# Reordering the seam between attention and expert feed-forward in a gated cross-attention kernel, with nine more filler matmuls

**Profile.** The page is one execution under the profiler, slowest core; times in us unless marked ns, Lnnn a source line. Parts: engine busy times, 40 slices in busy tenths (PEclk is TensorE's granted clock), DMA queues, the critical chain, the costliest instruction groups (busy, mean ns, idle before and its releaser), DMA issues.

```text
span 302.6 us, 7807 instructions
## 1 busy us (share of the span) xinstructions
PE 277.3 (92%) x2512; PEld 248.0 (82%) x2512; DVE 197.6 (65%) x670; ACT 166.1 (55%) x444; POOL 141.2 (47%) x266
## 2 busy tenths in 40 slices
PE   6899999999999999979877999999999999999950
PEld 3568897888888888868667998999888899889950
DVE  3579589999999999887858855654355433343530
ACT  3333566777767777655662744876438245534530
POOL 2435247778777765433564152485213433314230
PEclk9799999999999999997897999999999999999995
DMA  6999995110104555551150031321111122110320
GB/s 143 283 296 375 374 382 186 50 38 35 37 36 157 169 201 159 192 161 52 41 173 37 10 99 56 106 61 56 55 55 38 52 57 57 56 54 24 88 72 4
DMA packets 19855, 34.63 MB, mean 114 GB/s; under 512 B 2518, under 2 KB 14612, under 8 KB 19801
## 3 DMA queue, kind: packets, MB, share of 16 engines
q1 hardware_dynamic: 15513, 21.28, 22.0%
q0 software_dynamic: 4144, 12.62, 13.5%
q10 hardware_dynamic: 144, 0.07, 0.1%
HBM read 27.60 MB, written 6.75 MB: 114 GB/s over the span
## 4 chain that ended last, share of the span: by engine, by line
PE 79%; DVE 8%; issue 4%; DMA 2%; POOL 2%; ACT 1%; SPq 1%; DVEq 1%; ACTq 0%; POOLq 0%
PE pS L1816 21%; PE pB L1890 15%; PE pB L1592 11%; PE pB L1612 6%; PE pT L1502 6%; PE pA L1502 4%; PE pS L1546 3%; PE pA L1525 2%; PE pT L1525 2%; DMA cst<-in_consts_dram 2%; PE pT L1622 2%; DVE mx L908 1%; PE pS L1497 1%; PE pT L1861 1%; PE pT L1841 1%
## 5 line engine op out<-in xcount | busy, mean ns | idle before, releaser
L1816 PE MATMUL pS<-znf,W1c 128*128 128x128 f32 x576 | 72.7, 281 | 4.7 <-DVE ticks L1267 3.0
L1816 PEld LDWEIGHTS pS<-znf,W1c 128*128 128x128 f32 x576 | 68.5, 195 | 7.8 <-issue 5.7
L1890 PE MATMUL pB<-W2p,hT 128*128 128x256 f32 x408 | 53.5, 285 | 0.4 <-POOL W2p L443 0.4
L1890 PEld LDWEIGHTS pB<-W2p,hT 128*128 128x128 f32 x408 | 49.6, 189 | 2.0 <-issue 1.2
L1279 DVE TENSOR_SCALAR hA<-pS,b1s 128x128 f32<-128x128 f32 x72 | 20.3, 344 | 46.0 <-PE pS L1816 43.2
L437 POOL DMA_INDIRECT out_dram<-yo,idxs x17 | 17.8, 1046 | 68.7 <-DVE yo L1307 57.9
L751 ACT ACTIVATE hA<-pS,b1s 128x128 f32<-128x128 f32 x72 | 20.6, 368 | 42.9 <-PE pS L1816 39.2
L1592 PEld LDWEIGHTS pB<-VB,PT 128*128 128x128 f32 (+1 forms) x320 | 38.1, 192 | 4.7 <-issue 4.7
L1592 PE MATMUL pB<-VB,PT 128*128 128x51 f32 (+1 forms) x320 | 39.7, 272 | 2.0 <-DVE xs L938 1.5
L613 ACT ACTIVATE Pb<-Pb 128x616 f32<-128x616 f32 x32 | 22.9, 717 | 20.7 <-DVE Pb L916 20.5
L420 POOL DMA_INDIRECT zin<-rows_dram,idxg x21 | 21.3, 1015 | 16.9 <-issue 11.2
(11 more groups left out here) (271 smaller groups left out, 501.1 us busy)
## 6 DMA issues: line engine op xcount, KB each, us to landing
W1s<-in_L_ffn_W_dram SPq DMA_DIRECT2D x8, 1024.0 KB, 10.3
W2s<-in_L_ffn_W_dram SPq DMA_DIRECT2D x8, 1024.0 KB, 11.4
rows_dram<-pay POOLq DMA_DIRECT2D x16, 260.0 KB, 2.8
xs<-in_x_dram SPq DMA_DIRECT2D x3, 512.0 KB, 7.4
W2s<-in_sel_dram SPq DMA_DIRECT2D x1, 385.0 KB
zin<-rows_dram,idxg POOLq DMA_INDIRECT x21, 3.5
out_dram<-yo,idxs POOLq DMA_INDIRECT x17
W1s<-in_L_xattn_wk_dram SPq DMA_DIRECT2D x1, 256.0 KB, 3.2
```

What stands on the lines that cost most here:

```text
L1816: t = e.matmul(pS[:, 2 * (s % 2) + n, 128 * c:128 * c + 128], W1c[k][n][:, 128 * c:128 * c + 128], znf[s % 2][:, 128 * k:128 * k + 128], s ...
L1890: t = e.matmul(o, hT[s % 2][a][:, 128 * c:128 * c + 128], W2p[b_][c // 2][:, D * (c % 2):D * (c % 2) + D], start=False, stop=(c == 7 and a ...
```

**Starting point.**

| what | value |
|---|---|
| median of three runs | 306.64 us (304.52 to 306.95) |
| profiled execution, its own time / its span | 304.52 us / 302.6 us |
| granted TensorE clock over the span | 0.965 of full speed |
| busy share of TensorE / VectorE / ScalarE / GpSimd | 92% / 65% / 55% / 47% |
| TensorE busy and granted clock, 145 to 150 us | 3.83 of 5.00 us, 0.86 |
| the same, 150 to 155 us | 4.04 of 5.00 us, 0.80 |
| the same, 155 to 160 us | 2.99 of 5.00 us, 1.00 |
| the same, 160 to 165 us | 4.00 of 5.00 us, 0.72 |
| the same, 165 to 170 us | 5.00 of 5.00 us, 0.94 |

**Reference program.**

```python
x = x + tanh(g_xattn) * attention(layernorm(x), ctx)      # 16 heads of 16, 77 keys
xt = layernorm(x)                                          # 2048 x 256
p = softmax(xt @ Wr + br)                                  # 8 experts
gate, idx = max(p), argmax(p)
xn = layernorm(xt) * ln_g + ln_b
h = relu(xn @ W1[idx] + b1[idx])                           # 256 -> 1024
x = x + tanh(g_ffn) * gate * (h @ W2[idx] + b2[idx])       # 1024 -> 256
```

**Modification.** It alters the order of calls at the seam on four engines and gives TensorE three `warm` calls of 3, 3 and 8 matmuls where it had one of 5. Nothing that is computed changes. The first block is GpSimd's list, the second ScalarE's, the third and fourth VectorE's, the last TensorE's.

```diff
-WARM = (6, 3, 4, 5)
+WARM = (6, 3, 4, 8)
@@ GpSimd
             rstd2(y)
             gather(1)
+            rstd2(z)
             gather(2)
-            rstd2(z)
             store_row(y - 1)
@@ ScalarE
             W1_copy(0, 0, 1)
+            gate_exp(y - 1)
             W1_copy(0, 1, 1)
-            gate_exp(y - 1)
             z_row(y)
+            W2_high(0, 0)
             gate_exp(y)
-            W2_high(0, 0)
+            x2_row(z)
+            W2_high(0, 1)
             e.wait_ge(g["dve_lnb"], 1)
             layer_in(0)
-            x2_row(z)
-            W2_high(0, 1)
+            z_row(z)
             layer_in(1)
-            z_row(z)
             gate_exp(z)
@@ VectorE
+            first_values()
             e.wait_ge(g["pool_iota"], 1)
...
             resid(y)
             for _ in early:
                 pass
-            first_values()
             stats2(y)
@@
             norm(z)
-            together(router(y - 1))
-            logits(y)
-            together(router(y))
             e.tensor_scalar(empE, idsE[:, 2, :], 0.5, 8192.0, ALU.is_lt, ALU.mult).then_inc(g["dve_own"], 1)
...
             e.tensor_tensor(idxs[:, 0:KA], empE, idtE, ALU.add).then_inc(g["dve_idxs"], 1)
+            together(router(y - 1))
             resid(z)
             stats2(z)
             gate(y - 1)
+            logits(y)
+            together(router(y))
             gate(y)
             e.wait_ge(g["pe_b1"], 1)
...
+            logits(z)
+            together(router(z), rank(1))
+            gate(z)
             e.wait_ge(g["dve_slot"], 1)
             regs(0)
             for x_ in range(E):
                 e.wait_ge(d_W[x_], 32)
-            logits(z)
-            together(router(z), rank(1))
             W2_low(0, 0)
             W2_low(0, 1)
-            gate(z)
             regs(1)
             W1_copies(1)
@@ TensorE
-            attend(z, range(8))
+            attend(z, range(4))
             first_ids()
-            attend(z, range(8, NC))
+            attend(z, range(4, NC))
             counts(0)
+            warm(WARM[1], pS[:, 3, :])
             transpose_O(z)
+            warm(WARM[1], pS[:, 3, :])
             project(z)
+            ranks(1)
+            counts(1)
+            warm(WARM[3], pS[:, 3, :])
             first_bias()
-            warm(WARM[3], pS[:, 3, :])
             transpose_z(0)
             hidden(0, 0)
             transpose_z(1)
-            ranks(1)
-            counts(1)
             hidden(0, 1)
```

**After the run.** The edit cost 1.4% of the run time.

| | before | after |
|---|---|---|
| median | 306.64 us (304.52 to 312.26, 9 runs) | 310.2 us (308.88 to 312.66, 9 runs) |
| ratio, 95% interval | | 1.0142 (1.0096 to 1.0188) |
| profiled execution, its own time / its span | 304.52 us / 302.6 us | 310.29 us / 308.4 us |
| granted clock over the span | 0.965 | 0.97 |
| TensorE busy and granted clock, 145 to 150 us | 3.83 of 5.00, 0.86 | 5.00 of 5.00, 0.67 |

The change makes the kernel 1.42% slower, about 4.4 us. The ratio is that of the means, 306.15 and 310.51 us, without one run before the change (312.26 us) that fell in a slower state of the chip, so it is not quite the quotient of the medians. The two profiled executions lie 5.8 us apart, since the one before the change was the fastest of its nine, and 5.5 us of that is there when `hidden(1, 0)` starts: at 161.00 us before, at 166.54 us after.

What follows compares the result with a forecast made beforehand. TensorE was taken to bound the kernel, held at the change by VectorE's list. The tick came out 2.7 us later, taken as 2.3 us for partly full-clock warms: 306.64 + 2.3 = 308.9 us, range 305.0 to 311.5.

Steps and rivals of the forecast that it cites:

- VectorE's tick: Signal from VectorE's list that hidden(1, 0) waits for: at 160.79 us before, forecast at about 163.5 us, 2.7 us later.
- TensorE would idle at the ranking of tiles 11 to 14: At ranks(1), in-order TensorE waits nearly 3 us for router(y)'s one-hot, ready about 152.0 us behind resid(z).
- the residual of z at "149.4": resid(z) in VectorE's list, 150.26 us before, was to come perhaps 0.9 us sooner, as ids, norm(z) and project(z) move up.
- the eight filler matmuls would stand in series behind that wait: Eight warms on TensorE after ranks(1), ahead of first_bias and slot 0: 3.3 us, until about 155.6 us.
- The allowance of 0.4 us: Delay taken as 2.3 us instead of 2.7 us, since the warms may run partly at the full clock.
- the gate of z ahead of W2_low: gate(z) on VectorE needs an exponential that sits behind layer_in(1) on ScalarE, forecast done at 160.0 us.
- the price of W2_low, "1.29 us": W2_low in VectorE's list, on the tick's path: 1.29 us, the time it took before the change.
- The way to "not slower": Warms keep the upper clock, tick near 160.8 us, hidden(1, 0) and successor 2.05 instead of 2.63 us each: 305.5 us.
- The likeliest case: Whole kernel's time within 1% of before, chance 0.52; slower by over 1% had 0.38, faster by over 1% 0.10.

**Why the prediction was right in direction and short in size.**

The main cause of the measured outcome (1.0142 of the time before, about 4.4 us slower) is one move in VectorE's list: the routing of tile y was put behind the residual of tile z, which waits for TensorE's projection of z, while TensorE's list was made to want that routing right behind the same projection. With the routing alone put back ahead of the residual, everything else as changed, the kernel took 306.69 us against 306.72 us before, ratio 1.0003 (0.9965 to 1.0040).

Point by point:

- That the end moves with the start of slot 1's first matmuls, which wait for VectorE's tick, held: this start moved by 5.5 us and the span of the profiled execution by 5.8 us.
- That TensorE would idle at the ranking of tiles 11 to 14, until VectorE had the one-hot rows of tile y's routing, held in kind: nearly 3 us forecast, 2.64 us in the profile.
- The first step that failed is the residual of z at "149.4", which starts this chain. It came at 150.79 us, 1.4 us later. The forecast had let the six new filler matmuls ahead of the projection cost next to nothing; in the profiled execution the two calls of three took 1.28 and 1.49 us at the lower clock level. With the routing put back they took 0.81 us each at the upper level, and the projection was done 8.14 us after the start of the one of tile y; 149.4 us would have been 8.1 us after it.
- That the eight filler matmuls would stand in series behind that wait held, 3.3 us forecast, 3.46 us measured. The forecast left undecided whether they run at the lower or the upper clock level. In two traces with the wait of 2.64 us ahead of them the eight took 3.46 and 3.53 us, in three with at most 0.42 us ahead of them 1.89 us. The allowance of 0.4 us, from 2.7 to 2.3 us, for a partly full clock was therefore not due. A page of the Trainium skill, "TensorE: Matmul & The Clock Gate", section "What's actually happening", puts it that the default state is the throttled one and activity releases it; for the fillers the trace agrees, with 0.43 us each (3.46 by 8) behind the idle time and 0.24 us (1.89 by 8) without it. But a wait didn't always bring the lower level: with the eight fillers dropped, the sixteen matmuls behind a later wait of 3.48 us took 2.02 us.
- That the gate of z ahead of W2_low would make VectorE wait for an exponential behind slot 1's input on ScalarE held: a wait of 1.91 us, the exponential done at 161.9 us where 160.0 us was forecast.
- The second step that failed is the price of W2_low, "1.29 us", carried over from a place where it ran alone. In the changed kernel it took 2.37 us, 1.08 us more. The early gate also releases GpSimd's store of the row block and, behind it, GpSimd's own half of the W2 work, so both engines work on W2 at once: VectorE's second piece took 1762 ns instead of 693 ns or less, GpSimd's two pieces 1416 and 1722 ns instead of 1266 to 1295 ns. All four kernels with the early gate show it (2.36 to 2.40 us), all four with the late gate don't (1.29 us).
- The tick came at 166.31 us and not at 163.5 us. Of these 2.8 us, 1.4 us are the later projection, 1.1 us W2_low, and about 0.5 us came in between the residual and the exponential, in the ranking, the fillers and the work between them and slot 0; the issue time ahead of W2_low and the tick came out some 0.2 us shorter than forecast.
- The way to "not slower" (fillers at the upper level, tick where it was) is not what happened in the change, but it is a real regime: TensorE's new list alone, with the routing early, took 306.17 us against 307.3 us, ratio 0.9949 (0.9919 to 0.9979).
- The likeliest case was put within 1%, the measured ratio of 1.0142 lies beyond that, at the chance of 0.38. The median of 310.2 us lies 1.3 us from the forecast of 308.9 us, closer than the mechanism does: the tick was forecast 2.7 us later than before and came 5.5 us later in the profiled executions. That closeness is in part luck.

TensorE's list was not the culprit by itself, nor were the fillers. With that list put back and the other three as changed the kernel still took 311.17 us against 307.3 us (1.0121). The late routing then held up ScalarE, whose exponential for it waited 1.55 us ahead of slot 0's input, and TensorE stood 1.97 us for that input instead of 0.96 us; the early gate and the long W2_low came on top. With the eight fillers dropped the kernel took 309.47 us (1.0059): of their 3.3 us, 2.17 us came back as slower matmuls in slot 0.

What the gate's place costs in time is less sure than that it costs: put back alone it took hidden(1, 0) 2.2 us forward and the ratio to 1.0087 (1.0043 to 1.0131); put back beside the routing, 1.7 us forward and 0.9974 (0.9931 to 1.0017), intervals that overlap with those of the kernels they are set against. So the 1.0003 with the routing alone put back probably has two things in it that cancel, the gain of TensorE's list and the cost of the early gate. No run had the changed places of VectorE's slot values and indices alone; nothing in the run with routing and gate both put back, which keeps them, points to a cost. Why six fillers ahead of the projection met the lower clock level in some profiled executions and the upper one in others stays open.

**What to carry to other kernels.**

When work is reordered on several in-order engines at once, follow each new wait to the list of the engine that ends it: an operation moved forward on one engine wins only if its producer wasn't moved behind a wait for that same engine. Filler matmuls behind an idle time of TensorE were nearly twice as dear here as without one (3.46 against 1.89 us for eight), and there they also stand in front of the work that the other engines wait for. And before an element-wise operation is re-priced at a new place, see what the neighbour engine does there.

**What the runs showed of the hardware.**

VectorE and GpSimd held each other up when both did a `tensor_tensor` from two SBUF inputs: VectorE's piece of 128x512 fp32 took 1762 ns instead of 693 ns, 1.07 us more, and GpSimd's 1722 ns instead of at most 1295 ns. Four traces have the two at work together and show it (VectorE 1751 to 1787 ns), four have them apart and don't. The page "SBUF — State Buffer" of the Trainium skill, section "Who interferes with whom", states that a DVE instruction with two SBUF inputs contends with a GpSimd instruction that reads SBUF. The trace agrees, with these 1.07 us. It looks like an exclusive turn, which is argued from the times and not tested: the blocked piece started at 164.6 us, GpSimd's first piece ran from 164.4 us for 1416 ns to 165.8 us, and 165.8 less 164.6 is 1.2 us.

The same 16 matmuls of a hidden half took from 1.95 to 3.78 us in these traces, by the clock granted at that moment. The profiled executions of different kernels met the lower level at different places, also ahead of the seam, where no edit acts (from 140 to 142 us the granted clock was 0.56 before and 1.00 with the change); that is why the seam was measured from a common start, and why a difference of 1 us between two profiles is not yet a difference between two kernels.
